# A recommender head on one core: the pair's copy by column pairs in quarters, with the orders of ScalarE, TensorE and VectorE around it

## The edit

The pair's copy now has the layout (column pair, row, 2), and is made in four pieces of 49 rows per partition in place of two of 98; each piece reads its rows in order and writes two neighbouring columns together. The dots read every second element. The sums of 9 weight blocks (6 before) and the copies of the weights go to ScalarE. The first half of the pair is asked for when the second part of the weights is in, and the near/far constants are loaded behind both halves. VectorE makes the features ahead of the keys; the decoding of own rounds compares with 16 items in place of 32. Dots, one-hot work and the later rounds are interleaved on TensorE and ScalarE; the pair is chosen first, and VectorE's four score pieces come in one block with two reads of the choice between. At the end the branches are nested, and the picked scores are added by TensorE.

```diff
-        packed = sb("packed", [P, D, C2])
+        packed = sb("packed", [P, D // 2, C2, 2])
...
         def extra_rounds(eng, extra, one_round):
 
-            for span in SPANS:
-                made = eng.snap(extra // (2 * span) * (2 * span), min_val=0, max_val=MAX_ROUNDS)
-                with eng.If(made + span <= extra):
-                    with eng.Fori(0, span) as one:
-                        one_round(eng.snap(made + one + 1, min_val=1, max_val=MAX_ROUNDS))
+            with eng.If(extra > 0):
+                for span in SPANS:
+                    made = eng.snap(extra // (2 * span) * (2 * span), min_val=0, max_val=MAX_ROUNDS)
+                    with eng.If(made + span <= extra):
+                        with eng.Fori(0, span) as one:
+                            one_round(eng.snap(made + one + 1, min_val=1, max_val=MAX_ROUNDS))
+
+        def if_more(eng, n, one_slot, s=1):
+
+            if s < SLOTS:
+                with eng.If(n > s):
+                    one_slot(s)
+                    if_more(eng, n, one_slot, s + 1)
...
-            sp.dma_start(half_sb[:, :].bitcast(U16), half_dram[:, :]).then_inc(half_in, 16)
...
-            def whole(k):
+            def whole(k, t):
                 sp.dma_start(rows[k][:, :, :].rearrange("p c d -> p (c d)"),
-                             bass.AP(tables.tensor, BY_VEC[k] * VOCAB * D, [[C * D, P], [1, C * D]])).then_inc(vec_in[k], 16)
-
-            sp.wait_ge(w_first_in, 16)
+                             bass.AP(tables.tensor, t * VOCAB * D, [[C * D, P], [1, C * D]])).then_inc(vec_in[k], 16)
+
+            sp.wait_ge(w_rest_in, 16)
             pair_half(0)
 
-            sp.wait_ge(wsum_ready, 1 + TP - W_FIRST)
+            sp.wait_ge(wsum_ready, 1 + TP - W_VEC)
             pair_half(1)
-            for k in range(2):
-                sp.wait_ge(packed_ready, k + 1)
-                whole(k)
+            sp.dma_start(half_sb[:, :].bitcast(U16), half_dram[:, :]).then_inc(half_in, 16)
+            sp.wait_ge(packed_ready, PIECES)
+            whole(0, BY_VEC[0])
+            sp.wait_ge(packed_ready, 2 * PIECES)
+            whole(1, BY_VEC[1])
...
-            def pack(k):
-
+            def pack(k, piece):
+
+                of = slice(piece * CP, (piece + 1) * CP)
+                to = slice(k * C + piece * CP, k * C + (piece + 1) * CP)
                 act.wait_ge(pair_in[k], 16)
-                act.activation(packed[:, :, k * C:(k + 1) * C], rows[k][:, :, :].rearrange("p c d -> p d c"),
-                               ACT.Copy).then_inc(packed_ready, 1)
+                act.activation(packed[:, :, to, :].rearrange("p e c i -> p c e i"),
+                               rows[k][:, of, :].rearrange("p c (e i) -> p c e i", i=2), ACT.Copy).then_inc(packed_ready, 1)
...
+            act.wait_ge(w_rest_in, 16)
+            for c in range(W_FIRST, TP):
+                sum_block(c)
+            act.wait_ge(w_first_in, 16)
+            for c in range(W_VEC, W_FIRST):
+                sum_block(c)
+            act.wait_ge(w_moved, 1)
+            act.wait_ge(cleared, 1)
+            for o in range(2):
+                act.activation(w_cols[:, :, o:T:2], ps_wc[:, None, o, :].broadcast_to([D, QUADS, TP]), ACT.Copy,
+                               scale=1.0 / NTOP).then_inc(w_cols_ready, 1)
+            act.wait_ge(w_cols_ready, 2)
+            act.activation(w_pair[:, :, :], w_cols[:, 0, None, PAIR[0]:PAIR[1] + 1:PAIR[1] - PAIR[0]].broadcast_to([D, P // 2, 2]),
+                           ACT.Copy).then_inc(w_cols_ready, 1)
+            pack(0, 0)
+            act.wait_ge(w_wide, 1)
+            act.activation(w_scale[:, :], ps_wide[0], ACT.Copy).then_inc(w_scale_ready, 1)
+            for k in range(QUADS):
+                own = slice(k * TPAD, (k + 1) * TPAD)
+                act.activation(w_diag[own, k, :], ps_wrows[own, :], ACT.Copy).then_inc(w_diag_ready, 1)
+
+            pack(0, 1)
+            act.wait_ge(w_scale_ready, 1)
+            copy_turned(0)
+            for d in range(4):
+                make_diag(d)
+            copy_turned(1)
+            keep_weights(0)
+            pack(1, 0)
+            copy_turned(2)
+            keep_weights(1)
+            pack(1, 1)
+            keep_weights(2)
+            for d in range(4, 16):
+                make_diag(d)
+            act.wait_ge(features_turned, 1)
+            act.activation(features_t[:, :, :], ps_feat, ACT.Copy).then_inc(features_t_ready, 1)
+            for d in range(16, 24):
+                make_diag(d)
             act.wait_ge(full_in, 16)
-            for k in range(4):
-                mark_hot(0, k)
-            pack(0)
-            for k in range(4):
-                mark_hot(1, k)
-            for r in range(OWN):
-                copy_turned(r)
-                if r:
-                    keep_weights(r - 1)
-            keep_weights(OWN - 1)
-            pack(1)
-            act.wait_ge(w_scale_ready, 1)
-            for d in range(DIAGS):
+            for n in range(2):
+                for k in range(4):
+                    mark_hot(n, k)
+                    if k % 2:
+                        for d in range(24 + 8 * n + 4 * (k // 2), 28 + 8 * n + 4 * (k // 2)):
+                            make_diag(d)
+            for d in range(40, 44):
+                make_diag(d)
...
+            def dots_of_pair(d0, d1):
+                for d in range(d0, d1):
+                    pe.wait_ge(diag_made, d + 1)
+                    pe.matmul(ps_pair, diags[:, d % DIAGS, :], packed[:, d // 2, :, d % 2], start=d == 0, stop=d == D - 1).then_inc(diag_used, 1)
+
+            pe.wait_ge(partner_read, 1)
+            pe.wait_ge(packed_ready, 2 * PIECES)
+            dots_of_pair(0, 8)
+            pe.wait_ge(half_in, 16)
+            pe.wait_ge(features_ready, 1)
+            for t in range(4):
+                mm = pe.transpose(ps_feat[:, t, :], features[:, t, :, :, :], ident_h)
+            mm.then_inc(features_turned, 1)
+            dots_of_pair(8, 16)
+            pe.wait_ge(features_t_ready, 1)
+            nearness(0, 0)
+            nearness(0, 1)
+            dots_of_pair(16, 20)
+            nearness(0, 2)
+            nearness(0, 3)
+            dots_of_pair(20, 24)
...
+            dots_of_pair(54, D)
...
+            def choose(n):
+
+                pe.wait_ge(scores_ready[n], PIECES if n >= 2 else 1)
...
+            choose(0)
             for k in range(4):
-                nearness(2, order[2], k)
-            pe.wait_ge(scores_ready[1], 1)
-            choose(1, order[1])
+                nearness(2, k)
+
+            choose(1)
             for k in range(4):
-                nearness(3, order[3], k)
-            pe.wait_ge(scores_ready[2], 1)
-            choose(2, order[2])
-            pe.wait_ge(scores_ready[3], PIECES)
-            choose(3, order[3])
-
+                nearness(3, k)
+            choose(2)
             extra, in_last = load_slots(pe)
-            pe.wait_ge(chosen_read, 16)
+            choose(3)
...
             pe.wait_ge(sums_ready, 1)
-            pe.reg_alu(tail_steps, in_last * 2 - 1, 1, op=ALU.max)
+            for n in range(3):
+                pe.matmul(ps_end, ident[:, :], picked[:, n, :], start=n == 0, stop=False)
+            pe.wait_ge(end_ready, 2)
+            pe.matmul(ps_end, goes_to[:, :], end_sum[:, :], start=False, stop=False)
             pe.wait_ge(vec_tail, tail_steps)
-            pe.matmul(ps_end, ident[:, :], acc[:, 0:J], start=True, stop=False)
+            pe.matmul(ps_end, ident[:, :], acc[:, 0:J], start=False, stop=False)
             pe.matmul(ps_end, pair[:, :], acc[:, J:2 * J], start=False, stop=False)
-            pe.wait_ge(end_ready, 2)
-            pe.matmul(ps_end, goes_to[:, :], end_sum[:, :], start=False, stop=True).then_inc(logit_ready, 1)
+            pe.wait_ge(chosen_read, 16)
+            pe.matmul(ps_end, ident[:, :], picked[:, 3, :], start=False, stop=True).then_inc(logit_ready, 1)
...
             score(0, 0)
+            score(0, 1)
+            v.wait_ge(vec_in[1], 16)
+            score(1, 0)
+            read_chosen(0)
+            score(1, 1)
+            read_chosen(1)
+            add_up(0)
+            add_up(1)
+            add_up(2)
...
+            by_item(0, OWN, J, item_sum[:, :])
+            v.wait_ge(vec, step.n)
+            v.tensor_tensor(own_sum[:, :], own_sum[:, :], item_sum[:, :], ALU.add).then_inc(vec, step.up())
             add_up(3)
-            by_item(0, 4, acc[:, :])
             read_chosen(2)
-            read_chosen(3)
-            v.wait_ge(chosen_read, 16)
-            v.tensor_reduce(picked_sum[:, :], picked[:, :, :].rearrange("p t j -> p j t"), AX.X, ALU.add).then_inc(vec, step.up())
+            add_up(4)
+            by_item(OWN, STATIC, 2 * J, acc[:, :])
...
-            for s in range(1, SLOTS):
-                with v.If(in_last > s):
-                    dot_last(s).then_inc(vec_tail, 1)
-                    v.wait_ge(vec_tail, 2 * s)
```

(213 more changed lines are left out.)

46 lines of the change are left out of this document (12 added, 34 removed).

## The computation

```python
emb = jax.vmap(lambda tab, idx: tab[idx], in_axes=(0, 1))(tables, sparse_features)
sparse_vec = jnp.transpose(emb, (1, 0, 2)).reshape(B, NUM_TABLES * EMBED_DIM)
dense_vec = dense_features @ W_bot + b_bot
z = jnp.concatenate([sparse_vec, dense_vec], axis=1)
top = z @ W_top + b_top
out = jax.nn.sigmoid(jnp.mean(top, axis=1))
```

## Baseline

| | |
|---|---|
| time, median of 3 (range) | 121.74 us (121.48 to 122.32) |
| profiled execution, its time and its span | 122.05 us, 120.2 us |
| busy: TensorE, VectorE, ScalarE, GpSimd | 67.9, 86.9, 63.0, 58.4 us |
| the chain that ended last: TensorE, ScalarE, DMA, VectorE | 44%, 28%, 17%, 4% of the span |
| of which: `packed` on ScalarE, the pair's dots on TensorE | 18%, 18% |
| GpSimd's last gather begins | 79.07 us |

### One profiled run, no edit

The page is one execution under the profiler, slowest core; times in us unless marked ns, Lnnn a source line. Parts: engine busy times, 40 slices in busy tenths (PEclk is TensorE's granted clock), DMA queues, the critical chain, the costliest instruction groups (busy, mean ns, idle before and its releaser), DMA issues.

```text
span 120.2 us, 1366 instructions
## 1 busy us (share of the span) xinstructions
PE 67.9 (56%) x415; PEld 60.1 (50%) x415; DVE 86.9 (72%) x197; ACT 63.0 (52%) x114; POOL 58.4 (49%) x69
## 2 busy tenths in 40 slices
PE   0002657850079701000499999999997979970032
PEld 0001334740057500000379999999996969960031
DVE  2748930989999999999999999993051389669040
ACT  0670018899963599999626999950206252000000
POOL 3577777756777677777677677750000000000000
PEclk9999999999999985555557999999999999999655
DMA  3999999996199820166971111010000000000000
GB/s 97 344 365 409 364 414 404 413 415 220 32 335 446 342 49 23 22 147 277 444 306 31 22 31 23 22 33 5 0 0 0 0 3 5 0 0 0 0 5 3
DMA packets 5248, 18.19 MB, mean 151 GB/s; under 512 B 1543, under 2 KB 3655, under 8 KB 4727
## 3 DMA queue, kind: packets, MB, share of 16 engines
q1 hardware_dynamic: 2183, 15.12, 32.7%
q0 software_dynamic: 1888, 1.94, 6.3%
q10 hardware_dynamic: 1168, 1.03, 2.6%
HBM read 18.08 MB, written 0.01 MB: 150 GB/s over the span
## 4 chain that ended last, share of the span: by engine, by line
PE 44%; ACT 28%; DMA 17%; DVE 4%; issue 3%; DVEq 2%; SPq 0%
ACT packed L482 18%; PE ps_s L590 18%; DMA rows<-in_tables 10%; PE ps_sel L605 8%; DMA rows<-in_w_top 7%; PE ps_sel L643 6%; ACT diags L477 5%; ACT hot L471 4%; PE ps_a L643 3%; PE ps_turn L643 3%; PE ps_turn L596 2%; PE ps_near L561 1%; PE ps_sel L641 1%; DVEq L365 1%; DVEq L355 1%
## 5 line engine op out<-in xcount | busy, mean ns | idle before, releaser
L421 POOL DMA_INDIRECT got<-in_tables,flat x43 | 42.2, 982 | 13.8 <-issue 12.8
L482 ACT ACTIVATE packed<-rows 128x6272 f32<-128x6272 f32 x2 | 21.9, 10938 | 0.6 <-DMA rows<-in_tables 0.6
L590 PEld LDWEIGHTS ps_s<-packed,diags 128*128 128x128 f32 x128 | 21.4, 191 | 0.1
L590 PE MATMUL ps_s<-packed,diags 128*128 128x196 f32 x128 | 21.4, 329 | 0.0
L477 ACT ACTIVATE diags<-ident,w_scale 128x128 f32<-128x128 f32 x64 | 20.4, 400 | 0.0
L416 POOL DMA_INDIRECT got_e<-in_tables,flat_e x16 | 15.3, 955 | 7.2 <-issue 4.6
L964 DVE TENSOR_REDUCE scores<-rows 128x49 f32<-128x3136 f32 x4 | 13.7, 3420 | 0.1
L596 PE MATMUL ps_turn<-ident,is_tab 128*128 128x128 f32 x12 | 4.0, 434 | 17.3 <-ACT is_tab_t L487 13.8
L961 DVE TENSOR_TENSOR rows<-rows,ps_w 128x3136 f32<-128x3136 f32 x4 | 13.6, 3411 | 0.0
L561 PE MATMUL ps_near<-features_t,half_sb 128*128 128x128 bf16 x64 | 7.3, 265 | 9.9 <-ACT hot L471 9.2
L471 ACT ACTIVATE hot<-ps_near,full_sb 128x512 f32<-128x512 f32 x16 | 9.9, 684 | 4.7 <-PE ps_near L561 4.4
(11 more groups left out here) (177 smaller groups left out, 112.4 us busy)
## 6 DMA issues: line engine op xcount, KB each, us to landing
rows<-in_tables SPq DMA_DIRECT2D x4, 3136.0 KB, 11.4
half_sb<-half_const SPq DMA_DIRECT2D x1, 936.0 KB, 10.8
rows<-in_w_top SPq DMA_DIRECT2D x1, 896.0 KB, 8.3
rows<-in_w_top ACTq DMA_DIRECT2D x1, 768.0 KB, 4.9
got<-in_tables,flat POOLq DMA_INDIRECT x43, 2.4
got_e<-in_tables,flat_e POOLq DMA_INDIRECT x16, 8.0
full_sb<-full_const ACTq DMA_DIRECT2D x1, 235.0 KB, 6.4
idx<-in_sparse SPq DMA_DIRECT2D x1, 208.0 KB, 2.5
```

Of the source, the lines that this page charges most:

```text
L421: pool.indirect_dma_start(got[:, b, s, :], None, table_rows, bass.IndirectOffsetOnAxis(ap=flat[:, b, s:s + 1], axis=0)).then_inc(landed, 16)
L482: act.activation(packed[:, :, k * C:(k + 1) * C], rows[k][:, :, :].rearrange("p c d -> p d c"), ACT.Copy).then_inc(packed_ready, 1)
L590: return pe.matmul(ps_pair, diags[:, d % DIAGS, :], packed[:, d, :], start=d == 0, stop=d == D - 1)
```

## On the chip

New time over old: 0.8882, so faster.

The changed kernel takes 108.18 us, the median of 4 runs (107.62 to 108.47); the kernel before took 121.61 us beside it. The ratio is 0.8882, with a 95% interval of 0.8828 to 0.8936. The profiled execution took 108.32 us, with a span of 106.2 us.

The account below looks back on a forecast made before the run. Bound by ScalarE's copies, then TensorE's dots to near 67 us; from the choice at 70 us VectorE's reads, last score piece and tail reach 102.5, the ending adds 2.5: span 105, time 106.5 us, range 101 to 114.

Parts of the forecast that it names:

- Bound by ScalarE's copies and then the dots: Whole kernel: a chain through ScalarE and TensorE bounds it, two pair copies of 10.94 us each, then dots of 21.23 us.
- A quarter of the copy at an estimated 2.9 us: Pair's copy on ScalarE: 2.9 us a quarter from the plain copies, 11.6 us for four, last quarter copied at 35 us.
- The pair's halves in SBUF at 19 and 27 us: Pair's transfers: halves in SBUF at 19 and 27 us; the first had shared its queue with constants that now come later.
- VectorE scoring from about 39 us: VectorE: loses its idle 4.70 us and some copies, so it can score from about 39 us instead of 48.59.
- The end of the dots near 67 us: TensorE: 21 us of dots with some 9 us between them, ending near 67 us, 19 us earlier than before.
- VectorE ready for the choice at 60 us: VectorE: ready at 60 us, waits for the pair's choice until 70, and sets the end from there.
- The tail: VectorE after 70 us: four reads 2.3, last score piece 6.8, four reads 2.3, sums, remaining reads and tail about 20, to 102.5.
- From span to time: Whole kernel: a span of 105 us was taken to make 106.5 us of time.
- The feared case: Copy and dots: copies cost as before, dots double to 42 us, ending at 94, kernel 133 us; 0.03 chance of slower.

## Review

### Why the prediction was right, and which of its steps missed

The main cause: the pair's copy on ScalarE got cheaper, from 1.74 to 0.97 ns an element, on the path ahead of the pair's dots. Putting the old layout back into the changed kernel raised it from 108.18 to 117.42 us, so in this order the layout is worth 9.2 us of the 13.4 us gained. The other 4.3 us are what the new orders and the quarters bring with the old layout: 117.42 us, where the kernel before took 121.70 us beside it. No run takes these orders apart, except VectorE's in the scoring block (below). The layout alone in the old order brought 6.8 us (114.86 us): there ScalarE waited 3.76 us for masks behind the first copy, so of the 5 us that this copy got shorter, 1.1 us came through to the start of the second.

The Trainium skill's page "SBUF — State Buffer" (section "Door 1: The DMA port swizzle") states that SBUF works in lines of 16 bytes and that each access crossing to another line pays. The trace agrees in direction: the old copy read single numbers 256 bytes apart, at 1.74 ns an element, and the new one reads in order and writes pairs, at 0.97 ns. Reads and writes changed together, and no run takes them apart.

Point by point:

- Bound by ScalarE's copies and then the dots: right. The dots came forward from 64.83 to 35.72 us.
- A quarter of the copy at an estimated 2.9 us and the last one done at 35 us: measured 3.06 us and 35.6 us. The estimate doesn't say what it took off: the plain copy that it starts from, 598 ns for 512 elements, is 1.17 ns an element with its fixed part, which would make 3.7 us a quarter.
- The pair's halves in SBUF at 19 and 27 us, because the constants no longer share the queue ahead of them: they were there at 18.44 and about 27.1 us. But the first half's transfer got no shorter, 12.52 us where it took 11.96; it came earlier because it was asked for at 5.92 us in place of 9.50. What the later constants did for it is not shown by a run.
- VectorE scoring from about 39 us in place of 48.59, because it loses an idle 4.70 us and some copies: right, it began at 38.47 us.
- The end of the dots near 67 us: measured 66.94 us, but by errors that cancelled. The prediction put 21 us of dots and 9 us of work between them behind the last copy, which makes 65 us; the other 2 us have no term. The stretch lasted 31.2 us. From its later pieces (20 dot instructions, ten dots, in 3.47 us) a dot takes 0.347 us, 22.2 us for 64; the first eight took 5.56 us, 2.8 us more than at that pace. That makes 25 us of dots, 4 us more than put, and so about 6 us between them, 3 us less. (The page's 26.7 us of busy time counts each piece to its modelled end, when the next one has already begun.)
- VectorE ready for the choice at 60 us, waiting until 70, and setting the end from there: measured 58.9 and 70.47 us, a wait of 11.56 us. With the order of the kernel before put back in VectorE's scoring block alone, so that the last score piece (6.8 us) and 6.6 us of sums stand ahead of the reads and fill this wait, the kernel took 100.3 us, 7.9 us less than the changed kernel. So the new order on VectorE costs 7.9 us of what the rest of the change brought forward, and the measured gain is what is left.
- The tail: this step missed. From the choice at 70 us the prediction's pieces (2.3, 6.8, 2.3 and 20 us) make 101.4 us, and it wrote 102.5; the last read ended at 103.46 us. The first four reads took 3.7 us in place of 2.3, as each waited for the next part of the choice. The last 20 us had no price for the jump over the unused loop, and 2.89 us of them are VectorE doing nothing behind its last sum; with the loop's code left out that wait was 0.02 us and the kernel took 104.6 us. The missed sizes almost met, since the other work of these 20 us was about 2 us shorter than put. The kernel before shows 3.36 us without work at the same place, in steps of register work and branches, so its trace gave a reason for such a term:

```profile
114.49 0.15 DVE L1070 COPY own<-row_n 128x1 f32<-128x1 f32 x1 [3.36 <-issue]
```

- From span to time the prediction added 1.5 us; the profiled execution's own time is 2.1 us over its span (108.32 less 106.2).
- The feared case, in which pairs written far apart cost as much as before and every-second-element reads double the dots, didn't come: the copies fell by 44%, and those reads cost 4% (the last 20 dot instructions take 3.62 us in the changed kernel and 3.48 us in the same kernel with the old layout).

So the path was right, and the closeness of the time, 108.18 us for a forecast of 106.5, is in part luck: sizes along the path missed both ways and cancelled.

The Trainium skill's page "Runtime: NRT & Kernel Launch" (section "Instruction fetch mechanics") states that a taken branch to a target outside the fetched window makes the engine fetch the code there before it goes on. The run without the loop agrees in that the wait vanished with the code jumped over, 2.89 to 0.02 us. A second sign fits: in the changed kernel one packet (0.01 MB) of a DMA queue that the profile calls an instruction queue, q14, falls at 98.0 us, about 1 us into this wait. In the kernels with the old layout and with VectorE's old order, which keep the loop, one falls about 1 us into the same wait, and in the kernel without the loop none falls between 94 and 97.3 us. The profile doesn't say which engine that queue serves, so a fetch as the cause is likely but not shown.

### What to carry to other kernels

A copy that changes the order of a tile is worth trying in pairs: read in order, write two neighbours together, and let the next matmul read every second element, whose price was 4% here. When an upstream stage is shortened, look again at what the engine behind it does while it waits: work that stood ahead of the wait before (here a score piece of 6.8 us, and 6.6 us of sums, from 82.7 to 89.4 us) was moved behind it and took back 7.9 of the 21.3 us (13.4 and 7.9) that the rest of the change had brought. A skipped loop isn't always free: here the jump over it left VectorE without work for 2.8 us. To put such a jump where the engine would wait anyway is worth trying; no run here did it.

### What the runs showed of the hardware that was not expected

The branch over the unused loop leaves VectorE without work for 2.77 us on top of the branch itself. The chain of the changed kernel shows it:

```profile
96.98 0.08 DVEq L368
97.06 2.77 issue
99.83 0.10 DVE own L1131
```

The kernel before passed the same unused rounds in many short steps, and there no piece without any instruction is longer than 0.41 us between 111.1 and 114.5 us.

The granted clock in the rows did not always tell TensorE's pace. These are two stretches with the first eight dots, first of the changed kernel and then of the changed kernel with the old layout (columns: stretch and its length, busy us and count on TensorE, its weight loads, VectorE, ScalarE and GpSimd, then the granted clock as a share of 2.4 GHz, the DMA share and GB/s):

```profile
35.72:41.28 5.56, 5.56 (x18) 5.38 (x19) 4.56 (x6) 3.86 (x13) 4.08 (x5) 1.00 1.00 386
```

```profile
45.97:51.30 5.33, 5.33 (x16) 5.19 (x17) 5.30 (x2) 3.86 (x13) 3.95 (x5) 0.50 0.89 319
```

The eight dots take 5.56 us in both, 0.695 us each, which is twice the later 0.347 us of the changed kernel and the later 0.333 us with the old layout. The clock reads 1.00 in the one and 0.50, the 1.2 GHz level, in the other (whose row stops 0.23 us before the last of these dots ends). In both kernels TensorE had stood idle before them (1.75 and 0.85 us in the changed kernel, 4.71 and 3.33 us with the old layout). In the changed kernel without the loop the same eight dots took 4.36 us, after nearly the same idle times (1.76 and 0.83 us). What the clock truly was in the first stretch can't be told from these rows; its duration is that of the stretch that reads 0.50.
